# Two units of scores, two of added values, twice: a new order inside each middle step of a 16-head attention

**Trace summary.** One profiled execution on the slowest core, in us unless ns is written; L12 is line 12 of the kernel. 1 busy time (PEld: TensorE's weight loads), 2 busy tenths in 40 slices (PEclk: granted clock), 3 DMA queues, 4 the chain that ended last, 5 costly groups with the idle time before them and its releaser, 6 DMA issues. The chain is left out here.

```text
span 3403.1 us, 49941 instructions
## 1 busy us (share of the span) xinstructions
PE 3094.1 (91%) x17765; PEld 1917.1 (56%) x17765; DVE 2497.5 (73%) x4344; ACT 2107.7 (62%) x2573; POOL 2023.5 (59%) x1288
## 2 busy tenths in 40 slices
PE   5979889487358999999999999999999999999988
PEld 3757667233335556556556555655655655565436
DVE  6979898753348877887787787788778778778543
ACT  5757667145124766667667666666766766666652
POOL 3867666111233766667676676666767667666770
PEclk8989999566578999999999999999999999999998
DMA  1000000000230000000000000000000000000001
GB/s 64 1 1 1 1 1 1 13 1 1 84 83 9 1 7 7 4 7 1 10 8 1 9 2 7 7 4 7 1 9 8 1 7 2 7 7 1 7 1 36
DMA packets 25272, 36.86 MB, mean 11 GB/s; under 512 B 5668, under 2 KB 12968, under 8 KB 24904
## 3 DMA queue, kind: packets, MB, share of 16 engines
q1 hardware_dynamic: 23688, 30.55, 2.8%
q0 software_dynamic: 1344, 3.15, 0.4%
HBM read 29.95 MB, written 3.74 MB: 10 GB/s over the span
## 5 line engine op out<-in xcount | busy, mean ns | idle before, releaser
L2178 DVE TENSOR_REDUCE pair_peaks<-banks 128x1 f32<-128x512 f32 (+1 forms) x1800 | 1069.0, 663 | 296.1 <-PE banks L1988 295.0
L2108 ACT ACTIVATE pair_probs<-banks 128x1024 f32<-128x1024 f32 (+1 forms) x944 | 948.5, 1026 | 522.0 <-PE banks L2013 510.4
L2276 POOL TENSOR_TENSOR pair_total_pool<-pair_total_pool,pair_probs 128x1536 f32<-128x1536 f32 x208 | 726.7, 3494 | 574.4 <-DVE pair_total L2192 569.3
L2039 PE MATMUL banks<-pair_probs,pair_values 128*64 128x512 f32 (+1 forms) x3776 | 873.1, 600 | 0.0
L2265 POOL TENSOR_TENSOR pair_total_pool<-pair_total_pool,pair_probs 128x1024 f32<-128x1024 f32 x224 | 538.8, 2405 | 38.8 <-POOL pair_total_pool L2276 35.1
L2192 DVE TENSOR_TENSOR pair_total<-pair_total,pair_probs 128x512 f32<-128x512 f32 (+2 forms) x464 | 484.2, 1043 | 83.0 <-ACT pair_probs L2108 55.5
L1988 PE MATMUL banks<-pair_k_high,pair_q_high 64*128 64x512 f32 (+1 forms) x1920 | 521.7, 412 | 12.2 <-DVE pair_peaks L2171 10.1
L2039 PEld LDWEIGHTS banks<-pair_probs,pair_values 128*64 128x64 f32 (+1 forms) x3776 | 248.4, 136 | 457.9 <-issue 424.9
L2013 PE MATMUL banks<-pair_q_high,pair_k_high 64*128 64x512 f32 (+1 forms) x1888 | 452.3, 412 | 0.0
L2013 PE MATMUL banks<-pair_q_low,pair_k_high 64*128 64x512 f32 (+1 forms) x1888 | 432.6, 390 | 0.0
L2013 PE MATMUL banks<-pair_q_high,pair_k_low 64*128 64x512 f32 (+1 forms) x1888 | 432.5, 391 | 0.0
(11 more groups left out here) (336 smaller groups left out, 4100.9 us busy)
## 6 DMA issues: line engine op xcount, KB each, us to landing
expert_w<-in_fc SPq DMA_DIRECT2D x32, 256.0 KB, 3.8
pair_seed<-shift_rows SPq DMA_DIRECT2D x32, 256.0 KB, 3.4
context_rows<-in_ctx SPq DMA_DIRECT2D x10, 320.0 KB, 6.5
dense_w<-in_We SPq DMA_DIRECT2D x2, 1024.0 KB, 9.0
experts_in<-expert_zeros SPq DMA_DIRECT2D x1, 1024.0 KB, 3.8
expert_b<-in_fc_b SPq DMA_DIRECT2D x2, 512.0 KB, 4.9
expert_rows<-experts_in SPq DMA_DIRECT2D x16, 64.0 KB, 2.0
experts_out<-expert_result POOLq DMA_DIRECT2D x4, 256.0 KB, 4.3
```

The source lines that it names most:

```text
L2039: last = pe.matmul(out[heads[head], :], values[0:n, ring_of(h // 2, i // 4), i % 4, heads[head]], probs_of(h, i)[0:n, head, :], start=i == ...
L2108: act.activation(probs_of(h, i)[0:n], slot(e)[0:n], ACT.Exp, scale=1.0 / 8.0).then_inc(S["expd"].sem, 1)
L2178: v.reduce_max(peaks[:, head, t, b:b + 1], fill_bank(f, head)[:, 0:width(b)], axis=AX).then_inc(S["peaked"].sem, 1)
L2276: pool.tensor_tensor(pooled[:], pooled[:], three, ALU.add).then_inc(S["pooled"].sem, 1)
```

**Timings so far.**

- median of 3 runs: 3399.49 us (3398.23 to 3400.3)
- profiled execution, its time / its span: 3404.92 us / 3403.1 us
- PE busy: 3094.1 us (91%)
- DVE busy: 2497.5 us (73%)
- ACT busy: 2107.7 us (62%)
- POOL busy: 2023.5 us (59%)
- PE busy from 2000 to 2200 us, granted clock there: 198.87 us, 1.00

**Computes.**

```python
    def _L1_xcond_ref(x, latents, shift, scale, ln1_w, ln1_b, ln2_w, ln2_b, Wq, Wkv, Wo):
        DIM_HEAD = 64
        HEADS = 16
        ...
        q = jnp.einsum('bld,ed->ble', lat, Wq)
        kv_in = jnp.concatenate((x, lat), axis=-2)
        kv = jnp.einsum('bld,ed->ble', kv_in, Wkv)
        k, v = jnp.split(kv, 2, axis=-1)
        ...
        logits = jnp.einsum('bhqd,bhkd->bhqk', q * attn_scale, k * attn_scale)
        w = jax.nn.softmax(logits.astype(jnp.float32), axis=-1).astype(logits.dtype)
        out = jnp.einsum('bhqk,bhkd->bhqd', w, v)
        out = out.transpose(0, 2, 1, 3).reshape(b, n2, INNER)
        return jnp.einsum('ble,de->bld', out, Wo)
```

**Change tried.** Only the list of work is changed. In steps 1 to 13 of each half, two of the four units of added values (with the first of VectorE's two sums) now stand behind the second unit of scores; the other two stay behind the fourth. Before, the seeds of the next step's first and second unit were made at the end of a step. Now the third unit is seeded behind the first unit's scores (from step 2 on), and the next step's first unit behind the third unit's scores in even halves, and at the end of the step in odd halves and in the step that has the output. The second and fourth unit have the fourth product. Instructions and sizes are otherwise the same.

```diff
--- before.py
+++ after.py
@@ -1721,8 +1721,16 @@
                 order.append(("split", g + 1, block))
             if s == LAST and more:
                 order.append(ahead.pop(0))
-            for i in tiles_of(s):
+            split = 1 <= s < LAST
+            output = s == CHUNKS + 2 and h
+            for u, i in enumerate(tiles_of(s)):
                 order.append(("scores", h, i, ahead.pop(0) if ahead else None))
+                if split and u == 0 and s > 1:
+                    order.append(("seed", h, i + 2))
+                if split and u == 1:
+                    order += [("add", h, j) for j in tiles_of(s - 1)[0:2]] + [("sum", h, s, "first")]
+                if split and u == 2 and h % 2 == 0 and not output:
+                    order.append(("seed", h, i + 2))
             made = [None] * 4
             if h % 2 and g + 1 < PAIRS:
                 if s < LAST:
@@ -1751,16 +1759,16 @@
                     order.append(("shift", h + 1))
                 order += adds[2:4]
             else:
-                order += produce + [("add", h, i) for i in tiles_of(s - 1)]
-            order += [("sum", h, s, part) for part in ("first", "second")]
+                order += produce + [("add", h, i) for i in tiles_of(s - 1)[2:4]]
+            order += [("sum", h, s, part) for part in (("second",) if split else ("first", "second"))]
             order += [("pool", h, s, part) for part in (("first", "second", "third") if s == LAST else ("first", "second"))]
             if 1 <= s <= CHUNKS and h:
                 order.append(("invert", h - 1, s - 1))
             if s == CHUNKS and h:
                 order.append(("scale", h - 1))
-            if 1 <= s < LAST:
-                order += [("seed", h, i) for i in tiles_of(s + 1)[0:1 if s == CHUNKS + 2 and h else 2]]
-            if s == CHUNKS + 2 and h:
+            if split and (h % 2 or output):
+                order.append(("seed", h, 4 * s + 4))
+            if output:
                 order.append(("output", h - 1))
         assert not ahead
     h = HALVES - 1
```

**Estimate beforehand.** TensorE was taken to bound the pair stage; +20 us for switches, +27 us for odd-half seeds and +4 us for the last half gave +50 us, of which 46 were taken: 3445 us, range 3408 to 3475.

**After the run.** New time over old: 1.0526, so slower.

The changed kernel takes 3579.55 us (median of 4 runs, 3574.57 to 3582.15) against 3399.89 us of the kernel before: ratio 1.0526, 95% interval 1.0513 to 1.0538, 180 us slower. The prediction was 3445 us, range 3408 to 3475.

The account below looks back on a forecast made before the run.

Parts of the forecast that it names:

- TensorE bounds the stage, and only its gaps can change: Pair stage: TensorE is busy throughout, the number of products stays about the same, only small gaps between instructions can change.
- A second switch from scores to additions and back costs 0.44 us: TensorE, each step: 0.29 us gap ahead of the added values plus an estimated 0.15 us lost going back to scores.
- Without the old wait for a fill the switches cost net 0.1 us a step, 20 us in all: 195 steps with fills: second unit's last fill mostly stops waiting for VectorE, credit 0.34 us; net +0.1 us each, +20 us.
- In odd halves TensorE waits 0.3 us more for the first seed: Odd halves, 91 steps: next first unit's seed gets less cover from halved additions; some 0.3 us more each, +27 us.
- The last half, without fills, has nothing to win and loses 4 us: Last half: no fills, so no fill wait to win back against the switches; +4 us.
- The sum, +50 us: Whole kernel: switches net of fill waits, odd-half seeds and last half add to +50 us, of which 46 were taken.
- The way to the other side, 3390 us by fills further apart: 195 steps: if VectorE's lateness causes the gaps, spacing fills removes 0.3 us more each, 60 us; chance of faster 0.17.

**Why the prediction failed: nearly right about TensorE, blind to VectorE's sum.**

The main cause of the 180 us (3399.89 to 3579.55 us) is that the change moved VectorE's first sum (128x1024, both inputs in SBUF) from the end of the step to its middle, where GpSimd is adding from SBUF too. In odd halves GpSimd starts 0.06 us earlier, the sum lasts 3.41 us in place of 1.2, VectorE's reductions come late, and TensorE waits 1.5 us for the bank of a fill: an odd step goes from 10.16 to 12.10 us. In one ordinary step of these halves the sum happened to start first, by 0.28 us; it lasted 1.22 us and the step 10.65. With GpSimd's additions cut to an eighth, the changed kernel took 3453.8 us, 126 us less, while the same cut in the kernel before changed it by 2 us (3396.9 beside 3399.2). With all the work kept, and GpSimd's smaller addition and its split of the keys put behind the sum, it took 3461.3 us, 118 us less. So 118 to 126 of the 180 us are the collision.

Point by point:

- **TensorE bounds the stage, and only its gaps can change.** Right. TensorE runs the same products in both kernels, and what grew is the time between them: the 1.5 us wait for a fill in an odd step, and the switches.
- **A second switch from scores to additions and back costs 0.44 us.** The mechanism was right, the size a little high. After the change the additions start 0.44 us after the last pair of score products (2008.64 to 2009.08) where the usual pitch is 0.23, and half the additions plus the way back took 1.87 us, 0.15 more than four pairs at 0.43: together 0.36 us, where 0.44 was forecast. The Trainium skill, "TensorEngine Tiling (Array Packing)", section "Key Properties", states that changing the tiling mode drains TensorE; the trace agrees: scores use 64 rows of the array and additions 128, and the first product behind a change starts 0.44 us after the one before it in place of 0.23.
- **Without the old wait for a fill the switches cost net 0.1 us a step, 20 us in all.** Nearly right. With GpSimd's additions small, so with no collision, the even step was 8.53 us against 8.38, 0.15 us more: 16 us in 104 even steps. The wait of the second unit's last fill, 0.29 us before, was gone, as forecast.
- **In odd halves TensorE waits 0.3 us more for the first seed.** Right: the trace shows 2.17 us from the additions to the first score product in an odd step (2192.79 to 2194.96) and 1.87 us in an even one, where the seed comes earlier. With no collision the odd step (keys produced) was 10.63 us, 0.47 us more than before, where 0.4 was forecast.
- **The last half, without fills, has nothing to win and loses 4 us.** Wrong, by a little. Its ordinary step went from 7.72 to 7.62 us. Before, TensorE waited 0.43 us in each such step for ScalarE's exponential to free a slot; with additions between the second and the third unit that wait is gone, and it was about as long as what the second switch costs.
- **The sum, +50 us.** The runs without the collision come close: 53 us more than before with small additions, 62 us with the addition moved. A part of that is luck: with small additions the 15 halves with fills cost 57 us where 47 were forecast, and the last one gave 3 back where 4 were to be lost. The failure is a term that was missing, not a wrong one in the sum.
- **The way to the other side, 3390 us by fills further apart,** did not come about in any run. Even with nearly every fill wait gone the kernel took 3461 us, and the 0.29 us gap ahead of the additions shrank to 0.21.
- **The step that failed: the moved first sum of VectorE had no term at all.** The prediction spoke of VectorE only as the reader of fills. It did not follow the 1.35 us sum to its new place, and did not ask what GpSimd does there; the runs show 118 to 126 us for it. The kernel before had the answer in its rows:

```profile
2082.50 2.01 DVE L2192 TENSOR_TENSOR pair_total<-pair_total,pair_probs 128x1024 f32<-128x1024 f32 x2
2084.59 3.50 POOL L2276 TENSOR_TENSOR pair_total_pool<-pair_total_pool,pair_probs 128x1536 f32<-128x1536 f32 x1 [2.89 <-DVE pair_total L2192]
...
2085.96 4.87 DVE L2178 TENSOR_REDUCE pair_peaks<-banks 128x1 f32<-128x512 f32 x8 [0.59 <-PE banks L1988]
...
2088.25 2.39 POOL L2265 TENSOR_TENSOR pair_total_pool<-pair_total_pool,pair_probs 128x1024 f32<-128x1024 f32 x1 [0.17 <-POOL pair_total_pool L2276]
```

Both of GpSimd's additions (L2276, L2265) waited for VectorE's second sum (the end of the first row), so the two engines took turns. GpSimd adds from 2084.59 to 2090.6 us, and the first half of the eight reductions ends near 2088.4 us: just there the sum was moved.

The Trainium skill, "SBUF — State Buffer", section "Who interferes with whom", has the rule: a VectorE instruction with two SBUF inputs contends with a GpSimd instruction that reads SBUF, and "Issue order, not op shape, decides who blocks." The trace agrees on both. In an odd step the addition was first and the sum lasted until its end plus 1.1 us; in an even step the sum was first (by 0.16 us) and lasted 1.22 us, and GpSimd's addition took 3.30 us in place of 2.39. In even halves that costs next to nothing, since GpSimd has time to spare: the step is 8.55 us with the collision and 8.53 without.

What is only argued: why GpSimd comes first in odd halves. The starts of the two lie 0.06 us apart there and 0.16 us the other way in even halves, so 0.22 us decide. In an odd step TensorE comes back to the scores 0.30 us later than in an even one (2.17 against 1.87 us), and that delays the fills, and with them the sum, by enough. No run had, in an odd half, the seed early and the sum in the middle.

The change has a part that pays. With the additions split and both sums at the end, the moved seeds took 3523.5 us and the old ones 3566.7. But the split itself also takes cover away: both sums at the end, and in four steps of a half a reciprocal of 0.95 us behind them, then stood before the next reductions, and those steps were 0.7 to 0.8 us longer than the others. No variant that does all the work is faster than the kernel before.

**What to carry to other kernels.**

When a list of work is cut in halves, follow every engine's part to its new place, those with time to spare too, and look at what GpSimd runs there whenever a VectorE instruction with two SBUF inputs moves. Look in the old trace for engines that take turns because one waits for the other: that order may be what keeps them out of each other's way. And ask of a large block of TensorE work what it covers (seeds, sums, reciprocals), since its halves cover only half as much each.

**What the runs showed of the hardware.**

- The waiting for the other engine counts as busy time of the one that waits: a 128x1024 sum of VectorE was 1.21 us alone and 3.41 us behind an addition of GpSimd, with no idle time shown. A mean that grows with unchanged shapes (1352 to 2211 ns) is the mark to look for; the list of waits names GpSimd nowhere as what a sum waited for.
- The two took turns: VectorE's sum waited for one addition of GpSimd and then went ahead of GpSimd's next instruction, which lasted 2.25 us in place of 1.28.
- A small shift decides: starting 0.06 us behind the addition, the sum took 2.2 us longer and the odd step 1.45 us; starting 0.28 us ahead of it, it lost nothing.
- The first sum moved by itself cost more (407 us) than moved along with half the additions of TensorE (180 us in the whole change): there it had none of TensorE's additions to cover it.
